# First loop of a two-layer graph attention kernel: attention vector read from PSUM, two PSUM slots for the tile sums, a side value behind each head's columns, and an earlier first table of the second layer

### What does this kernel compute?

```python
def gatv2(x, src, dst, Ws, bs, Wd, bd, attn):      # N = 625 nodes, E = 10000 edges, DIM = 768
    H, D = attn.shape                              # layer 1: 8 heads of 96; layer 2: 1 head of 768
    fs = (x @ Ws + bs).reshape(-1, H, D)
    fd = (x @ Wd + bd).reshape(-1, H, D)
    e = jax.nn.leaky_relu(fs[src] + fd[dst], 0.2)
    logits = jnp.einsum('ehd,hd->eh', e, attn)
    m = jax.ops.segment_max(logits, dst, num_segments=N)
    ex = jnp.exp(logits - m[dst])
    denom = jax.ops.segment_sum(ex, dst, num_segments=N)
    alpha = ex / denom[dst]
    out = jax.ops.segment_sum(alpha[:, :, None] * fs[src], dst, num_segments=N)
    return jax.nn.elu(out)

h = relu(layernorm(x))
h = layer_norm(gatv2(h, ..., W1s, b1s, W1d, b1d, attn1) + h, ln1_w, ln1_b)
out = layer_norm(gatv2(h, ..., Wos, bos, Wod, bod, attno), lno_w, lno_b)
return x + out
```

### What does the change do?

Every table row of the first layer is laid out by head: 96 columns and then that head's side value, instead of 768 columns and then 8 side values. The add, which covered the side values before, is as it was; the reduction of edges 2 and 3 now takes 97 columns per head and gives the logits by itself, so the small add of side values (and its tile `redu`) is gone. The fold of edges 0 and 1 takes the last 17 columns of each head first and then five times 16, in 12 matmuls where there were 14, and leaves 17 values per head instead of 16.

The attention vector of the first layer's loop is copied once into PSUM banks 4 and 5 and read from there. These banks were the third slot of the tile sums, which now alternate between two slots. The loops of ScalarE and TensorE go over six tiles in a trip. The save of a tile takes three ScalarE instructions instead of two.

The projections' columns are split 480 and 288 instead of 384 and 384. The last table block of each layer is stored in two parts, the first when its first columns are done. In the second layer the two side values come each from one instruction, and the first table is made in the middle of the last node group; the attention vector's scaling is moved ahead of the nodes.

In the diff, the banks of the small products after the loop (now 5 and 6) and the names of tiles and semaphores are left out.

```diff
--- before.py
+++ after.py
@@ -33,6 +33,10 @@
     ROW = D + 8
     HALF = ROW // 2
+    HD = D // H1
+    CUT = HD * -(-5 * H1 // 8)
+    SPANS = ((0, CUT), (CUT, D))
+    assert ROW == H1 * (HD + 1) and H1 % 2 == 0
     EP = 125
...
@@ -102,6 +105,7 @@
         head_of = sb("head_of", [P, P])
+        A_BANK = 4
         diags = lnwb[:, :].rearrange("p (r g n) -> p r g n", r=RING, g=G)
...
@@ -329,8 +335,11 @@
         GROUPS = ((0, 1), (2, 3), (4,))
         BY_ACT = 4
-        PER = (6, 4)
+        SLOTS = (2, RING)
+        assert LOOPS % 2 == 0
+        PER = (5, 4)
         FOLD = 6
+        FW = HD // FOLD + 1
         ORDER = ((0, 1, 3, 2), (0, 1, 2, 3))
@@ -366,12 +375,25 @@
             earlier = len(range(k, 2 * NC, 4)) * l
-            return 16 * (earlier + len(range(k, n, 4)))
+            halves = (l + (n == 2 * NC)) if k == (2 * NC - 1) % 4 else 0
+            return 16 * (earlier + halves + len(range(k, n, 4)))
...
             return fflat[:, c * D:(c + 1) * D] if c < RING else zflat[:, (c - RING) * D:(c - RING + 1) * D]
+        def by_head(row):
+            return row.rearrange("p (h d) -> p h d", d=HD + 1)
+        def data_of(row):
+            return by_head(row)[:, :, 0:HD]
+        def side_of(row):
+            return by_head(row)[:, :, HD]
@@ -437,8 +459,13 @@
                     m, c = n // NC, n % NC
                     to = (fs_table, fd_table)[m][l]
+                    cut = 0
+                    if n == 2 * NC - 1:
+                        cut = CUT if l else CUT // HD * (HD + 1)
+                        sp.wait_ge(half_ready, l + 1)
+                        sp.dma_start(to[c * P:(c + 1) * P, 0:cut], tbl[:, n % 4, 0:cut]).then_inc(tbl_stored[n % 4], 16)
                     sp.wait_ge(tbl_ready, 2 * NC * l + n + 1)
-                    sp.dma_start(to[c * P:(c + 1) * P, :], tbl[:, n % 4, :]).then_inc(tbl_stored[n % 4], 16)
+                    sp.dma_start(to[c * P:(c + 1) * P, cut:ROW], tbl[:, n % 4, cut:ROW]).then_inc(tbl_stored[n % 4], 16)
@@ -552,8 +579,8 @@
                 po.wait_ge(exp_done[0], t + 1)
-                row = gring[:, t % RING, j, 0:D].rearrange("p (h d) -> p h d", h=H1)
-                nc.gpsimd.tensor_tensor(row, row, bc(gring[:, t % RING, j, D:D + H1], 2, D // H1), ALU.mult)\
+                row = gring[:, t % RING, j, :]
+                nc.gpsimd.tensor_tensor(data_of(row), data_of(row), bc(side_of(row), 2, HD), ALU.mult)\
                     .then_inc(prod3_ready, 1)
@@ -602,15 +629,17 @@
                 act.wait_ge(dlt_ready[l], t + 1)
                 if l == 0:
-                    nc.scalar.activation(gring[:, u, :, D:D + H1], dlt[:, u, :, :], ACT.Exp).then_inc(exp_done[l], 1)
+                    sides = gring[:, u, :, :].rearrange("p g (h d) -> p g h d", h=H1)[:, :, :, HD]
+                    nc.scalar.activation(sides, dlt[:, u, :, :], ACT.Exp).then_inc(exp_done[l], 1)
                     act.wait_ge(exp_done[l], t + 1)
                     for j in range(G - 2 if tail else G - 1):
                         if tail and j == 1:
-                            save(0, t - 1, (t - 1) % RING)
+                            save(0, t - 1, (t - 1) % 2)
                         for h in range(H1):
-                            part = gring[:, u, j, h * (D // H1):(h + 1) * (D // H1)]
+                            at = h * (HD + 1)
+                            part = gring[:, u, j, at:at + HD]
                             last = nc.scalar.activation(part, part, ACT.Copy,
-                                                        scale=gring[:, u, j, D + h:D + h + 1])
+                                                        scale=gring[:, u, j, at + HD:at + HD + 1])
                         last.then_inc(prod_ready[l], 1)
@@ -627,12 +656,20 @@
                 nc.scalar.activation(psf[:, 3072:3072 + D + 2], fring[:, u, 0:D + 2], ACT.Copy).then_inc(fd_up, 1)
-            def save(l, t, u):
+            def save(l, t, slot):
                 act.wait_ge(sum_mm[l], (t + 1) * G)
-                b = 2 * u
+                b = 2 * slot
                 row = vres[:, ds(t, 1), :].rearrange("p a n -> p (a n)")
-                nc.scalar.activation(row[:, 0:HALF], ps[:, b, 0:HALF], ACT.Copy)
-                nc.scalar.activation(row[:, HALF:ROW], ps[:, b + 1, 0:HALF], ACT.Copy).then_inc(sum_saved[l], 1)
+                if l:
+                    nc.scalar.activation(row[:, 0:HALF], ps[:, b, 0:HALF], ACT.Copy)
+                    nc.scalar.activation(row[:, HALF:ROW], ps[:, b + 1, 0:HALF], ACT.Copy).then_inc(sum_saved[l], 1)
+                    return
+                for k in range(2):
+                    nc.scalar.activation(row[:, k * (D // 2):(k + 1) * (D // 2)].rearrange("p (h d) -> p h d", d=HD),
+                                         data_of(ps[:, b + k, 0:HALF]), ACT.Copy)
+                nc.scalar.activation(row[:, D:ROW].rearrange("p (k h) -> p k h", k=2),
+                                     ps[:, b:b + 2, 0:HALF].rearrange("p k (h d) -> p k h d", d=HD + 1)[:, :, :, HD],
+                                     ACT.Copy).then_inc(sum_saved[l], 1)
@@ -656,14 +693,14 @@
                 assert QT == LOOPS * RING + 1
                 if l == 0:
-                    weigh(0, 0, 0)
-                    for t in range(1, RING):
-                        weigh(0, t, t)
-                        save(0, t - 1, t - 1)
-                    with act.Fori(1, LOOPS) as i:
-                        for u in range(RING):
-                            weigh(0, i * RING + u, u)
-                            save(0, i * RING + (u - 1), (u - 1) % RING)
+                    for t in range(SIX):
+                        weigh(0, t, t % RING)
+                        if t:
+                            save(0, t - 1, (t - 1) % 2)
+                    with act.Fori(1, LOOPS // 2) as i:
+                        for u in range(SIX):
+                            weigh(0, i * SIX + u, u % RING)
+                            save(0, i * SIX + (u - 1), (u - 1) % 2)
                     weigh(0, QT - 1, 0, True)
@@ -769,45 +806,57 @@
             def table_consts(l):
                 ve.wait_ge(attn_in, 16 * (l + 1))
-                step(ts(a02, a08[:, 0:D], 0.2, None, ALU.mult))
+                if l == 0:
+                    step(ts(a02, a08[:, 0:D], 0.2, None, ALU.mult))
                 step(ts(a08[:, 0:D], a08[:, 0:D], (0.8, -0.8)[l], None, ALU.mult))
                 if l:
                     step.note(nc.vector.memset(a08[:, D:D + 1], -1.0))
-                    step.note(nc.vector.memset(a08[:, D + 1:D + 2], 1.0))
-                for k in range(4):
-                    step(nc.vector.memset(tbl[:, k, D:ROW], 1.0))
+                    step(nc.vector.memset(a08[:, D + 1:D + 2], 1.0))
             def table(l, n):
-                H = heads[l]
                 m, k = n // NC, n % 4
-                wide = D // 2
+                row = tbl[:, k, :]
+                by = a08 if l else a02
                 ve.wait_ge(params_in[l], 32)
                 if n >= 4:
                     ve.wait_ge(tbl_stored[k], stored_count(l, k, n))
+                elif l:
+                    step.note(nc.vector.memset(row[:, D:ROW], 1.0))
                 b = 4 + 2 * (n % 2)
-                for hf in range(2):
-                    at = slice(hf * wide, (hf + 1) * wide)
+                for hf, (a, z1) in enumerate(SPANS):
+                    wide = z1 - a
+                    if l == 0:
+                        part = by_head(row)[:, a // HD:z1 // HD, :]
+                        to, side = part[:, :, 0:HD], part[:, :, HD]
+                        shaped = lambda v: v.rearrange("p (h d) -> p h d", d=HD)
+                    else:
+                        to, side = row[:, a:z1], lpart[:, hf:hf + 1]
+                        shaped = lambda v: v
                     ve.wait_ge(proj_mm, 2 * (2 * NC * l + n) + hf + 1)
-                    tt(tbl[:, k, at], ps[:, b + hf, 0:wide], bias[:, m, at], ALU.add).then_inc(proj_read, 1)
+                    tt(to, shaped(ps[:, b + hf, 0:wide]), shaped(bias[:, m, a:z1]), ALU.add).then_inc(proj_read, 1)
                     ve.wait_ge(proj_read, 2 * (2 * NC * l + n) + hf + 1)
-                    step(tt(tmp[:, at], tbl[:, k, at], a02[:, at], ALU.mult))
-                    if l == 0:
-                        last = nc.vector.reduce_sum(tbl[:, k, D + hf * (H // 2):D + (hf + 1) * (H // 2)],
-                                                    tmp[:, at].rearrange("p (h d) -> p h d", h=H // 2), axis=AX.X)
-                    else:
-                        last = nc.vector.reduce_sum(lpart[:, hf:hf + 1], tmp[:, at], axis=AX.X)
-                    if hf == 0:
+                    step(tt(shaped(tmp[:, a:z1]), to, shaped(by[:, a:z1]), ALU.mult))
+                    last = nc.vector.reduce_sum(side, shaped(tmp[:, a:z1]), axis=AX.X)
+                    if hf == 0 and n == 2 * NC - 1:
+                        last.then_inc(half_ready, 1)
+                    elif hf == 0:
```

(108 more changed lines are left out.)

### Where does the old version spend its time?

One profiled execution on the slowest core, in us unless ns is written; L12 is line 12 of the kernel. 1 busy time (PEld: TensorE's weight loads), 2 busy tenths in 40 slices (PEclk: granted clock), 3 DMA queues, 4 the chain that ended last, 5 costly groups with the idle time before them and its releaser, 6 DMA issues.

```text
span 1152.5 us, 14595 instructions
## 1 busy us (share of the span) xinstructions
PE 958.4 (83%) x4110; PEld 633.0 (55%) x4110; DVE 989.4 (86%) x1487; ACT 525.8 (46%) x1646; POOL 657.7 (57%) x542
## 2 busy tenths in 40 slices
PE   5999288899888898888899999667777777778995
PEld 3655266566555566555588755333444444444885
DVE  6675599999999999999897664399999999998965
ACT  2000267777776777777681310034444444444012
POOL 1176578888888888888300002157777777772000
PEclk9899599999999999999999999879999999999998
DMA  8322657777776777766400514258888888884201
GB/s 283 111 58 63 216 153 197 202 197 195 197 200 181 198 198 197 195 197 199 148 6 1 177 57 166 78 187 280 280 280 280 267 289 277 281 276 132 88 28 40
DMA packets 46670, 203.15 MB, mean 176 GB/s; under 512 B 9192, under 2 KB 9818, under 8 KB 46378
## 3 DMA queue, kind: packets, MB, share of 16 engines
q0 software_dynamic: 35776, 170.96, 49.4%
q1 hardware_dynamic: 10856, 31.73, 7.7%
HBM read 190.43 MB, written 12.23 MB: 176 GB/s over the span
## 4 chain that ended last, share of the span: by engine, by line
DVE 30%; PE 28%; issue 19%; POOL 18%; DMA 2%; ACT 2%; DVEq 1%; SPq 0%; ACTq 0%; POOLq 0%
POOL gring L528 15%; DVE z L1006 13%; PE ps L1272 13%; PE ps L1405 10%; DVE z L1054 7%; POOL fring L533 3%; PE ps L1372 2%; DVE lgt L1024 1%; DVE lgt L1028 1%; DMA gring<-fs_table,srcq 1%; PE ps L1408 1%; DMA fring<-fd_table,dstrow 1%; DVE gmax L1031 1%; DVE stats L742 1%; DVE z L1059 0%
## 5 line engine op out<-in xcount | busy, mean ns | idle before, releaser
L528 POOL DMA_INDIRECT gring<-fs_table,srcq x344 | 439.6, 1278 | 253.2 <-DMA fs_table<-vres 135.9
L1372 PE MATMUL ps<-gring,lnwb 128*128 128x388 f32 x688 | 237.8, 499 | 87.7 <-ACT lnwb L620 87.7
L1372 PE MATMUL ps<-gring,ident 128*128 128x388 f32 x688 | 256.1, 507 | 52.5 <-POOL gring L556 36.7
L612 ACT ACTIVATE gring<-gring 128x96 f32<-128x96 f32 x1024 | 276.7, 360 | 1.4
L1372 PEld LDWEIGHTS ps<-gring,lnwb 128*128 128x128 f32 x688 | 128.1, 191 | 195.7 <-ACT lnwb L620 85.4
L1372 PEld LDWEIGHTS ps<-gring,ident 128*128 128x128 f32 x688 | 121.9, 192 | 163.1 <-POOL gring L556 61.5
L1006 DVE TENSOR_TENSOR z<-gring,fring 128x1552 f32<-128x1552 f32 x86 | 153.4, 1784 | 17.1 <-DMA fring<-fd_table,dstrow 11.8
L1059 DVE SCALAR_TENSOR_TENSOR z<-z,a 128x770 f32<-128x770 f32 x172 | 158.5, 959 | 1.5
L1006 DVE TENSOR_TENSOR z<-gring,ps 128x1540 f32<-128x1540 f32 x86 | 150.8, 1754 | 9.8 <-ACT ps L628 9.6
L1054 DVE SCALAR_TENSOR_TENSOR z<-z,a 128x1536 f32<-128x1536 f32 x86 | 152.3, 1771 | 2.9
L1405 PE MATMUL ps<-vres,gring 128*128 x564 | 144.5, 396 | 3.0 <-POOLq L583 1.0
(11 more groups left out here) (261 smaller groups left out, 863.8 us busy)
## 6 DMA issues: line engine op xcount, KB each, us to landing
gring<-fs_table,srcq POOLq DMA_INDIRECT x344, 4.7
fs_table<-vres SPq DMA_DIRECT2D x10, 388.0 KB, 2.7
fd_table<-vres SPq DMA_DIRECT2D x10, 388.0 KB, 2.5
gring<-in_L_gnn_W1s_dram SPq DMA_DIRECT2D x1, 2304.0 KB, 10.4
vres<-in_L_gnn_W1d_dram SPq DMA_DIRECT2D x1, 2304.0 KB, 18.3
gring<-in_L_gnn_Wos_dram SPq DMA_DIRECT2D x1, 2304.0 KB, 8.4
vres<-in_L_gnn_Wod_dram SPq DMA_DIRECT2D x1, 2304.0 KB, 11.8
h_saved<-vres SPq DMA_DIRECT2D x1, 1920.0 KB, 8.8
```

Source lines behind the costliest of these rows:

```text
L528: po.indirect_dma_start(gring[:, u, j, :], None, fs_table[l], bass.IndirectOffsetOnAxis(ap=srcq[:, t, j:j + 1], axis=0))\
L612: last = nc.scalar.activation(part, part, ACT.Copy, scale=gring[:, u, j, D + h:D + h + 1])
L1372: last = mm(ps[:, 2 * u + hf, 0:HALF], by, gring[:, u, j, hf * HALF:(hf + 1) * HALF], start=(at == 0), stop=(at == G - 1), skip_group_chec ...
```

### How long did it take before?

| | us |
|---|---|
| median of 3 runs | 1158.84 |
| lowest and highest | 1153.96, 1161.32 |
| the profiled execution's own time | 1154.31 |
| its span | 1152.5 |
| VectorE (DVE) busy | 989.4 (86%) |
| TensorE (PE) busy | 958.4 (83%) |
| GpSimd (POOL) busy | 657.7 (57%) |
| ScalarE (ACT) busy | 525.8 (46%) |

### What happened to the run time?

Faster: a run takes 1.4% less time than it did.

The changed kernel takes 1140.91 us (median of 4 runs, 1139.64 to 1147.49), the kernel before 1158.8 us: a ratio of 0.9863, with a 95% interval of 0.9839 to 0.9887. The profiled execution has a span of 1139.9 us, 12.6 us under the 1152.5 us of before. The two medians lie 17.9 us apart: the profiled execution of before, 1154.31 us, was near the fastest of its runs (1153.96 to 1161.32). What follows accounts for the 12.6 us of the two traces.

What follows compares the result with a forecast made beforehand. The prediction took VectorE to bound the first loop. It summed 11 us for the loop, 2 for the second layer's first table and 1 for the split stores, about 14 us, to 1144.5 us, range 1137 to 1153.

Steps and rivals of the forecast that it cites:

- The main cause: First loop: the small add of side values leaves VectorE's instruction stream, and its time comes off directly, about 11 us.
- about 0.29 us goes: First loop, each tile's end: without the small add, the maximum can start near 402.70 instead of 402.99.
- the term of 11 us in the sum: First loop: the small add gone, less two longer reductions, net 0.25 us a tile, about 11 us.
- The 17 ns more for each of the two reductions: First loop: the two reductions each take 16 more columns, some 17 ns apiece at about 1.05 ns a column.
- from PSUM should cost what it did: First loop, VectorE's weighing: 1540 columns with one operand in PSUM took 1754 ns, 1552 with both in SBUF 1769 ns.
- GpSimd holds nobody up now: First loop: a 1.48 us gather may get shorter when the weighing reads PSUM, but this was left out of the gain.
- The named way to slower: First loop: a gather slips behind a big VectorE instruction, VectorE waits 0.5 us a tile, 21 us more, about 1166 us.
- Two slots hold nobody up: First loop, tile sums: two slots delay nobody, since ScalarE saves a tile before it weighs the next but one.
- The second layer's first table: Second layer's tables: TensorE stood 2.21 us for the first table's read; made early, that goes, about 2 us.
- The split last store: Last table block of each layer: the split store and the narrower second half give some 0.5 us a layer.

### Why was the prediction right in its time and wrong in its reason?

The forecast was 1144.5 us (1137 to 1153), faster by over 1%; measured were 1140.91 us, 1.4% faster. The main cause forecast was not the one at work.

**The main cause.** In the first loop VectorE's small instructions with two operands in SBUF stood until GpSimd's weighing of the fourth edge had ended. Before the change this fell on the small add of side values: a mean of 400 ns over 43 tiles where 165 ns is undisturbed, 10.1 us in all, and the loop got shorter by 9.8 us. The change ended the stall in all but seven tiles, and it took both of its parts. The attention vector's move to PSUM alone shifted GpSimd against VectorE: with the small add in place, it brought the loop from 428.3 to 423.2 us and left six tiles held. Without the small add and with the vector in PSUM the loop is 418.4 us. In the tile looked at, GpSimd's weighing now ends at 404.87, and VectorE's next small instruction with two SBUF operands starts at 405.72. What shows it is an exchange of order alone: with the attention vector back in SBUF the kernel took 1165.9 us, slower than the 1158.8 us of before, with the difference instruction held to 903 ns on average; with GpSimd's weighing then put ahead of its destination gather it took 1142.05 us, with the difference at 193 ns. In every tile of these kernels in which such an instruction overlapped the full weighing, it ended 0.04 to 0.06 us behind it, and where the small add did not overlap it, in no kernel did it take more than 180 ns.

The Trainium skill, "SBUF — State Buffer", section "Who interferes with whom", has this as a rule: "A DVE instruction with two SBUF inputs contends with a GpSimd instruction that reads SBUF". Its section "Summary: rules for kernel authors" says that the second one to issue "**fully blocks** until the first finishes". The traces agree in where the held instruction ends: a difference that started at 401.35 beside a weighing of GpSimd that ended at 402.29 ended at 402.35 after 1.00 us, which is 0.06 us behind the weighing, while a maximum with one operand ran beside it in 0.21 us.

The loops add up with the stalls. A stall is the mean above the undisturbed length, times 43; undisturbed are 193 ns for the difference, and for the small add 165 ns in the kernel before, 176 ns where it was put back with two SBUF operands and 167 ns with one in PSUM.

| kernel | us | loop, first to last difference | stalled instruction, mean | stall, us | loop without it |
|---|---|---|---|---|---|
| before | 1158.8 | 428.2 | small add, 400 ns | 10.1 | 418.1 |
| changed | 1140.9 | 418.4 | difference, 235 ns | 1.8 | 416.6 |
| vector in SBUF | 1165.9 | 445.6 | difference, 903 ns | 30.5 | 415.1 |
| small add back, two SBUF operands | 1144.0 | 423.2 | small add, 295 ns | 5.1 | 418.1 |
| small add back, one operand in PSUM | 1140.7 | 418.1 | difference, 239 ns | 2.0 | 416.1 |
| vector in SBUF and small add | 1150.6 | 428.3 | small add, 393 ns | 9.3 | 419.0 |
| vector in SBUF, weighing early | 1142.1 | 419.0 | none, 193 ns | 0.0 | 419.0 |

Between these kernels the loops differ by 27 us; without the stalls, by 4 us. One kernel does not fit in: with the vector in SBUF and the weighing cut to one head of eight, the difference took 214 ns and the loop still 434.4 us, of which 11.3 us were waits for TensorE. In its stretch without such waits it took 9.95 us a tile, as the changed kernel does (9.94 us), against 10.58 us with the full weighing.

**The step that failed: without the small add "about 0.29 us goes" in each tile.** Net of two longer reductions it is the term of 11 us in the sum, 0.25 us a tile. The size of the loop's gain was nearly met (9.8 us) and its source was not. That the sizes meet is luck: a steady tile got only 0.12 us shorter, 5 us over the loop, and most of the rest comes from three tiles in which the add had stood for 1.57 us. The small add by itself cost nothing: put back with one operand in PSUM, the kernel took 1140.73 us, the same as without it. Without the add there is a wait of 0.23 us between the reduction of the folds and the maximum, for the reduction's own semaphore, and the add had filled it. Of its 0.32 us in the timeline half was a stall, and the forecast took the whole for the instruction's price. The sign was there to be read: 16 columns took 400 ns on average, and in the loop's first tile 165 ns. The 17 ns more for each of the two reductions came out as forecast (1753 to 1770 ns, and 415 to 431 ns).

**That VectorE's weighing "from PSUM should cost what it did" was right, and that nothing else would follow from it was wrong.** This is the big instruction that multiplies by the attention vector. Over the whole loop it went from 1771 to 1754 ns, 1.5 us for all 86 of them. But beside it GpSimd's gathers take about 0.95 us instead of 1.48 us, and GpSimd starts its own weighing 1.41 us ahead of VectorE's reduction of the folds instead of 0.88 us. With the vector in SBUF, taking the small add away made the kernel slower, 1165.9 us against 1150.6 us, and with the vector in PSUM it made it faster, 1140.9 us against 1144.0 us. In each of these pairs both kernels differ in the small add alone: taking it away pays only with the vector in PSUM.

**"GpSimd holds nobody up now" was wrong**: it held VectorE for 10.1 us, though the view of waits had no such row. A stall of this kind stands inside the instruction's length and not in idle time.

**The named way to slower** (gathers that stay tied to VectorE's big instructions while the small ones shrink, about 1166 us) is close in number to the run with the vector in SBUF, 1165.9 us. The way was another: VectorE waited for no rows there, only for GpSimd's weighing.

**"Two slots hold nobody up" is not contradicted**: with the vector in SBUF and the small add back, the loop is 428.3 us with two slots, against 428.2 us in the kernel before with three. Six tiles in a trip and the shorter fold came with the two slots and were not taken apart from them.

**The second layer's first table**, made earlier, was forecast at 2 us; its stage gave 4.1 us. TensorE's wait of 2.21 us went as said. Behind it, in the kernel before, 24 matmuls took 9.65 instead of 7.91 us at a lower granted clock, and that went too. The six kernels of the experiments hold this part too and take 98.6 to 98.8 us from the load of the second layer's weights to the end of its projections, as the changed one does (98.63 us), against 102.76 us before. No run undid this part alone.

**The split last store**, in front of each loop, was forecast at 0.5 us a layer. The first loop starts 1.1 us earlier in the changed kernel and 0.5 to 1.9 us earlier in the six kernels of the experiments. From the end of the second layer's projections to the first add of its loop it was 10.34 us and is 9.56 us (9.36 to 9.93 us in the six). So the size fits, but it is hardly larger than the spread between executions. No run undid this part alone either. The second layer's loop itself, which these kernels have in common, took 302.9 to 306.6 us in them (304.4 us before), a spread larger than this gain.

**Not in the sum**: 2.7 us lost after the first loop, from its last difference to the load of the second layer's weights (70.4 us before, 73.1 us after). TensorE's granted clock was 1.00 there before and fell to 0.59 and 0.73 over two stretches of 5 us in the changed kernel, so that twelve matmuls of the last tile took 6.62 us instead of 4.18 us. This does not follow the loop's length: in the kernel with the vector in SBUF and the small add back, whose loop is as long as before, the clock fell to 0.61 and 0.71 at the same place and the stretch took 73.1 us. Nor does it come with every kernel that holds the rest of the change: with the vector in SBUF and no small add the clock stayed at 1.00 and the stretch took 70.4 us, as before the change, while with GpSimd's weighing then put ahead of its gather the clock fell to 0.66 and the stretch took 74.8 us. What brings the fall stays open.

**Left open**: why GpSimd's weighing settles where it does. Its start lies 0.88 us ahead of the folds' reduction before the change, 1.41 us ahead after it, and 0.38 us behind it with the vector in SBUF and no small add. These are places in one tile of each kernel. The runs show them and their price, not what fixes them.

### What carries over to other kernels?

An instruction of VectorE with two SBUF operands and a length out of proportion to its size (400 ns for 16 columns) is to be laid beside GpSimd's timeline before its removal is priced. Move one operand to PSUM, or move GpSimd's instruction to where VectorE works with one SBUF operand: exchanging two instructions on GpSimd was worth 24 us here, with the attention vector in SBUF. A part of a change that is harmless by its own length can be the one that shifts two engines against each other, so parts are judged together.

### What did the runs show of the hardware?

- A small VectorE instruction with two SBUF operands that starts beside GpSimd's weighing of 1.47 us ends 0.04 to 0.06 us behind it. With one operand in PSUM the same add ran beside it in its undisturbed 167 ns.

- GpSimd is lengthened too. A gather that it issued beside VectorE's weighing with two SBUF operands took about 1.48 us and ended 0.8 us after that instruction. Beside the same instruction with one operand in PSUM it took 0.95 us. Two gathers, the first with the attention vector in SBUF and the second with it in PSUM, each with its neighbour on VectorE:

```profile
407.55 1.76 DVE L1102 SCALAR_TENSOR_TENSOR z<-z,a 128x1536 f32<-128x1536 f32 x1
408.64 1.48 POOL L555 DMA_INDIRECT gring<-fs_table,srcq  x1 [0.30 <-issue]
```

```profile
407.63 1.76 DVE L1102 SCALAR_TENSOR_TENSOR z<-z,ps 128x1536 f32<-128x1536 f32 x1
408.71 0.95 POOL L555 DMA_INDIRECT gring<-fs_table,srcq  x1 [0.30 <-issue]
```

- A wait for the semaphore of VectorE's own reduction from PSUM took 0.23 us inside the loop and 0.03 us in the first, unrolled tiles (the reduction ends at 135.53, the maximum starts at 135.56). An instruction of 167 ns fits into it at no cost inside the loop: the two start 0.66 us apart with it and without. In the first, unrolled tiles they start 0.62 us apart with it and 0.47 us without.
